# A Mamba block on eight cores: ternary weights through an int16 write on VectorE, and a fifth state given to GpSimd

## The chip, the cores and the metric

The kernel runs on the eight cores of one Trainium2 chip. Each core has five engines that run their own queues of instructions and wait for one another by semaphores: TensorE (PE in the rows), VectorE (DVE), ScalarE (ACT), GpSimd (POOL) and SyncE (SP), which issues the transfers. The metric is the device time of the slowest core, in microseconds (us). A run is timed several times; beside that one execution is recorded by the hardware profiler, and all rows come from that one.

## The reference

The input is x, four sequences of 1024 tokens with 512 channels. The block is `x = x + scan(layernorm(x))`, then `x = x + ffn(layernorm(x))`.

```python
# the scan: R = 64, 16 states n, delta and u per channel d, B and C per state
x_dbl = einsum('bld,ed->ble', x, W_xproj)            # dlt (64), B (16), C (16)
delta = softplus(einsum('blr,dr->bld', dlt, W_dt) + b_dt)
h = exp(delta * A) * h + delta * B * u               # one token after the other
y = einsum('bdn,bn->bd', h, C) + x * D

# the FFN: h = bitlinear(x, w_fc); h = gelu(h); bitlinear(h, w_proj)
def ternarize_weights(w):
    gamma = mean(abs(w))
    return sign(round(w / (gamma + EPS))) * gamma
def bitlinear(x, w):
    xn = layer_norm(x)
    return einsum('bsd,od->bso', absmax_quant(xn), ternarize_weights(w))
```

What matters here are two things: the sixteen recurrences in each of 512 channels, and the two weight matrices, each of which is divided by its mean magnitude, rounded and cut to -1, 0 or 1.

## The kernel before

Each core computes half a sequence, 512 tokens ("own"). The scan of a second half starts from a state that the first half leaves. So each core also takes the 512 tokens that lie ahead of its own (the "lead", zeros for a first half) and works out, for each of 16 states and 4 groups of 128 channels, the one start value `hst`. These are the 64 steps of the lead; the start value is a sum over tokens of three factors, so no scan is needed there.

**Stages.** Head (layer norm, projections, softplus and running sums of the lead), the 64 steps of the lead, 72 scans of the own half, the FFN in four tiles of 128 tokens. The projections and softplus of the own half, and the ternary form of the first weight matrix, have no stage of their own: their instructions stand between the steps of the lead. The second matrix is made ternary in the FFN, ahead of its first use.

**A step of the lead.** ScalarE raises `dsum` to a decay (`decay`, line 678, into a ring of eight buffers of the tile `da`; the ring shares its memory with the weights' tile, so its writes appear in rows as `w`). A second factor comes from TensorE or from GpSimd. TensorE makes a "fill" in PSUM (`by_diagonal`, line 951): the tile `dut` times a diagonal matrix of B, which GpSimd has made (`diagonal`, line 491). GpSimd instead makes a "product" (`direct`, line 505) of `work_lead` and of a row of B that a transfer has spread over all partitions (`b_wide`, in the tile `hh`). VectorE multiplies and sums both factors into `hst` in one instruction, line 1308 for a fill, line 1305 for a product. A product's decay goes into one single bank, `da_direct` (`decay_direct`, line 686, rows show it as `aux`), so the next of them may start only when VectorE has done the step of the one before:

```python
if k == 0:
    act.wait_ge(z_ready, ND)
else:
    act.wait_ge(step_done, step_of_direct[k - 1] + 1)
nc.scalar.activation(da_direct, dsum[:, a, 0:CH], ACT.Exp, scale=neg_a[:, a, n:n + 1]).then_inc(exp_ready, 1)
```

Products have four buffers (`pp`). Fills take turns in three PSUM banks (`dbu` and one half of `aux`); `da_direct` is the other half of `aux`. `POOL_STEPS` lists the steps that are GpSimd's: 16 of 64, four states by four channel groups.

**What sets the order.** Each engine runs its instructions in the order in which the code emits them. Every engine's code loops over the 64 steps, and the table `AT` says at which step an extra instruction stands: `dve_r0`, for instance, is the step ahead of which VectorE makes the first softplus edit. `DIAG_AT` does the same for GpSimd's diagonals. The extras on VectorE are the magnitudes of a part of the first weight piece (line 1228), `gamma` (1234 to 1240, which gives `inv_gam`), and for the own half `one_plus` (1189), `positive` (1203) and `add_ln` (1211); on GpSimd `correction` (472) and `du` (483); on ScalarE the other magnitudes (605), evacuations of PSUM (609, 632, 636, 672), absolute value and exponential of the softplus (641, 645), its logarithm (663).

**Ternary weights.** Both matrices lie as four pieces of 128x2048. GpSimd multiplies a piece by `inv_gam` and adds 1.5 * 2^23, which rounds it to an integer in fp32 (`round_weights`, line 311). Then either ScalarE takes the sign of it less that constant (`signs_on_act`, 316: pieces 0, 2, 4, 6), or VectorE subtracts and cuts in two instructions (`signs_on_dve`, 321 and 323: pieces 1, 3, 5, 7). The semaphores `rounded`, `tern_act` and `tern_dve` tell when.

**End of the lead.** After its last decay ScalarE makes scaled copies of `dut` (`scale_b`, line 698, four for a state), TensorE turns them into a fill of the own half (`by_transpose`, 959), and VectorE's scans (line 1334) use one such fill and one decay each. `bs`, the tile of the copies, has held the diagonals of the lead before.

**The FFN.** For a tile, VectorE finds the row maxima (1366, 1377), GpSimd turns them into scales by short chains of 128x1 operations (568 to 576, 582 to 586), VectorE scales (1371 for the first product, `quantise_h`, 1389, for the second), ScalarE rounds to a high half in f16 (826, 831), VectorE makes the low half (1395), TensorE multiplies both by the ternary weights (1069 and 1117), and ScalarE applies gelu (803, 814). GpSimd's four rounds of the second matrix stand between its chains.

Of the kernel before, what the change touches and what calls it, by code (L numbers as in the profile page):

```python
# [26 lines left out]
def build(nc, x_own, x_lead, wx_t, wdt_t, b_dt, a_log, d_param, w_pieces, out):  # L27
# [69 lines left out]
    SIGN_BY_DVE = (1, 3, 5, 7)  # L97
# [7 lines left out]
        pe_ut0=4, pe_ut1=5, pe_ut2=5, pe_ut3=7, pe_dc0=9, pe_dc1=10, pe_dc2=13, pe_dc3=14, pe_bt=18, pe_z0=22,  # L105
        pe_z1=22, pe_z2=22, pe_z3=26, pe_gamma=16, pe_dut0=52, pe_dut1=55, dve_r0=23, dve_z0=32, dve_r1=30, dve_z1=42,
        dve_gamma=15, abs0=9, abs0b=1, abs1=1, abs2=6, skip_dg=51, act_lead_dut0=0, act_lead_dut1=1, act_lead_dut2=2,
        act_lead_dut3=2, act_ut0=7, act_ut1=10, act_dc=18, act_bt=20, act_z0=26, act_e0=26, act_z1=28, act_e1=31,
        act_ln=37, act_dut0=57, act_dut1=62, abs3=1, round0=28, round1=39, round2=42, round3=52, sign0=37, sign1=30,
        sign2=55, sign3=53, corr0=41, corr1=42, du0=43, du1=58, ln0=37, ln1=48,  # L110
# [9 lines left out]
    DIAG_AT = [None, None, 4, 4, 9, 17, 22, 27, 27, 41, 43, 56]  # L120

    with ExitStack() as ctx:
# [122 lines left out]
        rounded = sem("rounded")  # L245
        clipped = sem("clipped")
        tern_dve = sem("tern_dve")
        tern_act = sem("tern_act")
# [1241 lines left out]
```

## Time and profile before

| | us |
|---|---|
| median of 3 runs (from 257.31 to 258.01) | 257.68 |
| the profiled execution's own time | 257.53 |
| its span, first to last instruction (core 4, the slowest) | 255.7 |
| busy in the span: PE / DVE / ACT / POOL | 226.9 / 214.4 / 199.5 / 162.4 |

The shares of busy time are means over stages with different limits. In the table of stretches, the lead is 32.60 to 97.80, the scans are 97.80 to 186.60, and the FFN follows. A number in brackets behind a row of a timeline is the idle time of that engine just before, and what ended it; xN says how many instructions a row holds.

### The profile page before, as it was taken

What the parts mean: (1) busy time and instruction counts of PE and PEld (TensorE: products, weight loads), DVE (VectorE), ACT (ScalarE), POOL (GpSimd) and SP (SyncE); (2) the same over time, 40 slices, a digit from 0 to 9 for tenths busy, and PEclk for the clock granted to TensorE, in tenths of its full rate; (3) what the DMA queues carried; (4) which work ended last, traced back from release to release, by engine and by line L of the source; (5) the groups of instructions that cost most, each with busy time, mean ns of one, the idle gap of its engine ahead of it and who ended that gap; (6) DMA issues with size and microseconds to landing.
All of it is one profiled execution on the core that took longest, in us unless ns stands there. A gap on an engine that the chain in (4) does not pass through costs nothing. (4 is left out here: it accounts for less than half of the span.)

```text
span 255.7 us, 4552 instructions; the slowest of 8 cores (252.7 to 255.7 us)
## 1 busy us (share of the span) xinstructions
PE 226.9 (89%) x1574; PEld 178.2 (70%) x1574; DVE 214.4 (84%) x360; ACT 199.5 (78%) x325; POOL 162.4 (64%) x184
## 2 busy tenths in 40 slices
PE   5878569999778996999999989988999978999995
PEld 5747468777777995889897877965754534555574
DVE  3569955977999989999999999999999899879431
ACT  2349896999979999999978959989428899885210
POOL 3014796999689504998989999988368882041000
PEclk9999968999999999799999999999999999999999
DMA  6898600000053289910000000000000000001101
GB/s 154 259 337 256 205 0 0 4 5 0 3 192 137 44 287 264 331 67 0 3 3 0 3 0 0 3 0 0 5 0 0 3 1 0 0 3 40 42 37 48
DMA packets 4672, 17.47 MB, mean 68 GB/s; under 512 B 1237, under 2 KB 1493, under 8 KB 2986
## 3 DMA queue, kind: packets, MB, share of 16 engines
q1 hardware_dynamic: 4650, 17.18, 21.4%
q8 instruction: 13, 0.21, 0.4%
q14 instruction: 9, 0.07, 0.1%
HBM read 16.09 MB, written 1.09 MB: 67 GB/s over the span
## 5 line engine op out<-in xcount | busy, mean ns | idle before, releaser
L547 POOL TENSOR_TENSOR pp<-hh,cb 128x512 f32<-128x512 f32 (+1 forms) x62 | 73.4, 1216 | 21.3 <-DVE hh L1334 20.2
L678 ACT ACTIVATE w<-delta,neg_a 128x512 f32<-128x512 f32 x64 | 45.3, 722 | 6.4 <-DVE hh L1334 6.4
L981 PE MATMUL y<-ident,pp 128*128 128x128 f32 x256 | 42.8, 286 | 6.6 <-POOL pp L547 4.0
L1334 DVE TENSOR_TENSOR_SCAN hh<-w,hst,aux 128x512 f32<-128x512 f32 (+1 forms) x40 | 42.8, 1100 | 1.4 <-PE aux L951 1.1
L981 PEld LDWEIGHTS y<-ident,pp 128*128 128x128 f32 x256 | 28.7, 143 | 15.9 <-POOL pp L547 11.7
L1334 DVE TENSOR_TENSOR_SCAN hh<-w,hst,dbu 128x512 f32<-128x512 f32 (+1 forms) x32 | 37.0, 1194 | 0.6 <-PE dbu L959 0.4
L951 PE MATMUL dbu<-bs,dut 128*128 128x128 f32 x256 | 34.1, 286 | 0.9 <-DVE w L1308 0.6
L951 PEld LDWEIGHTS dbu<-bs,dut 128*128 128x128 f32 x256 | 32.2, 201 | 3.1 <-issue 2.4
L698 ACT ACTIVATE bs<-dut,bt 128x512 f32<-128x512 f32 x48 | 34.3, 721 | 0.0
L678 ACT ACTIVATE w<-dsum,neg_a 128x512 f32<-128x512 f32 x48 | 31.5, 713 | 0.0
L1069 PE MATMUL y<-w,delta 128*128 128x512 f16 x128 | 29.4, 379 | 1.5 <-DVE delta L1395 1.5
L1117 PE MATMUL aux<-w,cb 128*128 128x512 f16 (+1 forms) x128 | 26.8, 352 | 0.0
L1308 DVE SCALAR_TENSOR_TENSOR w<-w,dbu 128x512 f32<-128x512 f32 x32 | 21.4, 681 | 3.3 <-PE dbu L951 3.2
L951 PE MATMUL aux<-bs,dut 128*128 128x128 f32 x128 | 18.2, 287 | 6.4 <-DVE w L1308 4.2
L1069 PEld LDWEIGHTS y<-w,delta 128*128 128x128 f16 x128 | 12.3, 98 | 15.1 <-DVE delta L1395 2.5
L951 PEld LDWEIGHTS aux<-bs,dut 128*128 128x128 f32 x128 | 16.5, 200 | 8.9 <-issue 6.5
L505 POOL TENSOR_TENSOR pp<-work_lead,hh 128x512 f32<-128x512 f32 x16 | 20.8, 1309 | 2.4 <-DVE pp L1305 2.3
L1117 PEld LDWEIGHTS aux<-w,cb 128*128 128x128 f16 x128 | 12.5, 98 | 9.0
L959 PE MATMUL aux<-ident,bs 128*128 128x128 f32 x104 | 16.6, 274 | 0.8 <-DVE hh L1334 0.6
L831 ACT ACTIVATE cb<-y 128x512 f16<-128x512 f32 x12 | 7.0, 592 | 10.9 <-PE y L1100 10.9
L959 PE MATMUL dbu<-ident,bs 128*128 128x128 f32 x88 | 14.4, 287 | 0.2 <-ACT bs L698 0.2
L491 POOL TENSOR_TENSOR bs<-ident,bt 128x512 f32<-128x512 f32 x12 | 12.5, 1052 | 3.2 <-ACT bt L636 3.2
(186 smaller groups left out, 451.8 us busy)
## 6 DMA issues: line engine op xcount, KB each, us to landing
cb<-in_w_pieces SPq DMA_DIRECT2D x4, 1024.0 KB, 10.5
cb<-c_dram SPq DMA_DIRECT2D x4, 1024.0 KB, 6.7
xl<-in_x_lead SPq DMA_DIRECT2D x4, 256.0 KB, 4.0
xo<-in_x_own SPq DMA_DIRECT2D x2, 512.0 KB, 9.0
hh<-b_dram SPq DMA_DIRECT2D x1, 1024.0 KB, 8.1
work_lead<-in_w_pieces SPq DMA_DIRECT2D x1, 1024.0 KB, 6.9
dsum<-in_w_pieces SPq DMA_DIRECT2D x1, 1024.0 KB, 11.2
xl<-in_w_pieces SPq DMA_DIRECT2D x1, 1024.0 KB, 13.2
```

What stands on the lines that cost most here:

```text
L491: nc.gpsimd.tensor_tensor(lead_dg[:, j] if c == LEAD else dg[:, j % 2], ident[:, :].unsqueeze(1).to_broadcast([P, NT, P]), bt[:, c, :, n:n ...
L505: nc.gpsimd.tensor_tensor(pp[:, k % 4], work[LEAD][:, a * CH:(a + 1) * CH], b_wide[:, n - DIRECT[0]], ALU.mult).then_inc(direct_done, 1)
L547: nc.gpsimd.tensor_tensor(pp[:, r % 4, lo:hi], hh[:, r % 4, lo:hi], cb[:, n // per, n % per * CH + lo:n % per * CH + hi], ALU.mult).then_i ...
L678: nc.scalar.activation(da[:, g % DA], source, ACT.Exp, scale=neg_a[:, a, n:n + 1]).then_inc(exp_ready, 1)
L698: nc.scalar.activation(bs[:, m % BS, t * D:(t + 1) * D], dut[:, OWN, t], ACT.Copy, scale=bt[:, OWN, t, n:n + 1]).then_inc(bs_ready, 1)
L951: i = nc.tensor.matmul(fill[bank_of(f)][:, t * P:(t + 1) * P], dut[:, c, t, a * P:(a + 1) * P], lead_dg[:, j, t] if c == LEAD else dg[:, j ...
L959: i = nc.tensor.transpose(fill[bank_of(f)][:, t * P:(t + 1) * P], bs[:, m % BS, t * D + a * P:t * D + (a + 1) * P], ident[:, :])
L981: i = nc.tensor.matmul(y[:, t, a * P:(a + 1) * P], pp[:, r % 4, t * P:(t + 1) * P], ident[:, :], is_transpose=True, start=(s == 0), stop=( ...
L1069: m = nc.tensor.matmul(zb[:, k], part[:, i, a * P:(a + 1) * P], w1[:, a, k * 512:(k + 1) * 512], start=(v == 0 and a == 0), stop=(v == 1 a ...
L1117: m = nc.tensor.matmul(acc[:, cols], part[:, i % 2, q * P:(q + 1) * P], w2[:, q, cols], start=(k == 0 and v == 0 and a == 0), stop=(k == H ...
L1308: nc.vector.scalar_tensor_tensor(da[:, i % DA], da[:, i % DA], 1.0, fill[bank_of(k)], ALU.mult, ALU.mult, accum_out=hst[:, s:s + 1]).then_ ...
L1334: nc.vector.tensor_tensor_scan(hh[:, r % 4, lo:hi], da[:, (STEPS + s) % DA, lo:hi], fill[bank_of(fill_of_own[r])][:, lo:hi], hst[:, s:s + ...
```

## The change

A weight piece is now multiplied by `inv_gam` in one instruction whose output is an int16, so that the write rounds it; the int16 lie in the memory of the f16 weights (`w_int`). In a second instruction VectorE cuts the integers to -1, 0 and 1 and writes f16 over them. The first is done by VectorE (`round_on_dve`) for six pieces and by ScalarE (`round_on_act`) for pieces 4 and 6, in the FFN; the second by VectorE for all eight. GpSimd's rounds and ScalarE's signs are gone.

A fifth state goes to GpSimd: 20 products, 44 fills and 11 diagonals instead of 16, 48 and 12. Its row of B needs a transfer of its own, 256 KB, which stands on SP's queue between that of the other four rows and the fourth weight piece. `POOL_STEPS`, `AT` and `DIAG_AT` have new numbers.

```diff
-    N_DIRECT = 4
+    N_DIRECT = 5
-    POOL_STEPS = [5, 6, 7, 9, 11, 13, 15, 19, 22, 26, 34, 37, 40, 42, 54, 62]
+    POOL_STEPS = [4, 5, 9, 11, 12, 15, 17, 19, 21, 25, 31, 36, 39, 40, 43, 50, 52, 55, 57, 62]
-    SIGN_BY_DVE = (1, 3, 5, 7)
+    ROUND_BY_ACT = (4, 6)
...
+        w_int = w[:, :, :].bitcast(I16)
...
-        b_wide = hh
+        b_wide = [hh[:, k] for k in range(ND)] + [bs[:, BS - 1, D * NT - CH:]]
...
-        def round_weights(pool, k, values):
-            nc.gpsimd.tensor_scalar(values, values, inv_gam[:, k // CG:k // CG + 1], ROUNDER, ALU.mult, ALU.add).then_inc(rounded, 1)
-        def signs_on_act(act, k, values):
-            act.wait_ge(rounded, k + 1)
-            nc.scalar.activation(w[:, k], values, ACT.Sign, bias=minus_rounder[:, :]).then_inc(tern_act, 1)
-        def signs_on_dve(dve, k, values):
-            dve.wait_ge(rounded, k + 1)
-            nc.vector.tensor_scalar(w[:, k], values, ROUNDER, 1.0, ALU.subtract, ALU.min).then_inc(clipped, 1)
-            dve.wait_ge(clipped, SIGN_BY_DVE.index(k) + 1)
-            nc.vector.tensor_scalar(w[:, k], w[:, k], -1.0, None, ALU.max).then_inc(tern_dve, 1)
+        def round_on_dve(dve, k):
+            dve.wait_ge(gam_ready, 4 * (k // CG) + 4)
+            nc.vector.tensor_scalar(w_int[:, k], raw[k], inv_gam[:, k // CG:k // CG + 1], None, ALU.mult).then_inc(rounded_dve, 1)
+        def round_on_act(act, k):
+            act.wait_ge(gam_ready, 4 * (k // CG) + 4)
+            nc.scalar.activation(w_int[:, k], raw[k], ACT.Copy, scale=inv_gam[:, k // CG:k // CG + 1]).then_inc(rounded_act, 1)
+        def clip_weights(dve, k):
+            dve.wait_ge(*rounding_of[k])
+            nc.vector.tensor_scalar(w[:, k], w_int[:, k], 1.0, -1.0, ALU.min, ALU.max).then_inc(ternary, 1)
...
-                sp.dma_start(b_wide[:, :, :].rearrange("p n t -> p (n t)"),
-                             b_dram.rearrange("n t -> (n t)").partition_broadcast(P)).then_inc(b_wide_in, 16)
+                sp.dma_start(hh[:, :, :].rearrange("p n t -> p (n t)"),
+                             b_dram[0:ND, :].rearrange("n t -> (n t)").partition_broadcast(P)).then_inc(b_wide_in, 16)
+                sp.dma_start(b_wide[ND], b_dram[ND, :].partition_broadcast(P)).then_inc(b_wide_in, 16)
...
-                scale_x(0)
-                scale_x(1)
-                pool.wait_ge(gam_ready, 8)
-                round_weights(pool, CG, raw[CG])
-                scale_x(2)
-                round_weights(pool, CG + 1, raw[CG + 1])
-                scale_x(3)
-                for k in range(CG + 2, WP):
-                    round_weights(pool, k, raw[k])
+                for i in range(TILES):
+                    scale_x(i)
...
                 low_x(3)
-                signs_on_dve(dve, CG + 1, raw[CG + 1])
+                clip_weights(dve, CG)
+                round_on_dve(dve, CG + 1)
+                clip_weights(dve, CG + 1)
                 quantise_h(1)
                 low_h(0, 0)
                 low_h(0, 1)
-                signs_on_dve(dve, CG + 3, raw[CG + 3])
+                clip_weights(dve, CG + 2)
+                round_on_dve(dve, CG + 3)
+                clip_weights(dve, CG + 3)
```

Of the numbers of `AT`, those that the prediction speaks of: on VectorE `dve_r0` 23 to 25 and `dve_z0` 32 to 28, the rounds at 21, 25, 36 and 52, the clips at 22, 30, 57 and 62, the magnitudes of the first piece from 9 and 1 to 5 and 0; on ScalarE the magnitudes of the others from 1, 6 and 1 to 0, 0 and 5, the exponential's steps from 26 to 25, the evacuations of the own `dut` from 57 and 62 to 54 and 56.

VectorE, in the lead just after gamma. Line 1305 is a step of a product, 1308 one of a fill, 1189 is the softplus edit. Before:

```order
L1240 RECIPROCAL inv_gam<-gam_eps 128x1
L1305 SCALAR_TENSOR_TENSOR pp,hst<-pp,aux 128x512
L1308 SCALAR_TENSOR_TENSOR w,hst<-w,dbu 128x512 x2
L1308 SCALAR_TENSOR_TENSOR w,hst<-w,aux 128x512
L1305 SCALAR_TENSOR_TENSOR pp,hst<-pp,aux 128x512
L1308 SCALAR_TENSOR_TENSOR w,hst<-w,dbu 128x512 x2
L1305 SCALAR_TENSOR_TENSOR pp,hst<-pp,aux 128x512
L1189 TENSOR_SCALAR dut<-xl 128x1024
```

And now, the same place, where 1294 is a step of a product, 1297 one of a fill, 1176 the edit, 312 the round and 322 the clip:

```order
L1227 RECIPROCAL inv_gam<-gam_eps 128x1
L1294 SCALAR_TENSOR_TENSOR pp,hst<-pp,aux 128x512
L1297 SCALAR_TENSOR_TENSOR w,hst<-w,dbu 128x512
L312 TENSOR_SCALAR w<-cb,inv_gam 128x2048
L1294 SCALAR_TENSOR_TENSOR pp,hst<-pp,aux 128x512
L322 TENSOR_SCALAR w<-w 128x2048
L1297 SCALAR_TENSOR_TENSOR w,hst<-w,dbu 128x512
L1297 SCALAR_TENSOR_TENSOR w,hst<-w,aux 128x512
L1297 SCALAR_TENSOR_TENSOR w,hst<-w,dbu 128x512
L312 TENSOR_SCALAR w<-cb,inv_gam 128x2048
L1176 TENSOR_SCALAR dut<-xl 128x1024
```

Between gamma and the edit there were eight steps; now there are six, and two rounds and a clip. Gamma itself stands four steps later than before.

ScalarE at the end of the lead, with what an instruction waits for: 678 is a decay of a fill's step, 686 one of a product's, 672 evacuates the own `dut`, 698 is a scaled copy for the own half. Before:

```order
L678 ACTIVATE w<-dsum,neg_a 128x512 [waits step_done] x11
L686 ACTIVATE aux<-dsum,neg_a 128x512 [waits step_done]
L316 ACTIVATE w<-cb,minus_rounder 128x2048 [waits rounded]
L678 ACTIVATE w<-dsum,neg_a 128x512 [waits step_done] x2
L672 ACTIVATE dut<-y 128x1024 [waits dut_full]
L678 ACTIVATE w<-dsum,neg_a 128x512 [waits step_done] x5
L672 ACTIVATE dut<-y 128x1024 [waits dut_full]
L686 ACTIVATE aux<-dsum,neg_a 128x512 [waits step_done]
L678 ACTIVATE w<-dsum,neg_a 128x512 [waits step_done]
L698 ACTIVATE bs<-dut,bt 128x512 [waits dut_ready,fill_done]
```

And now, where 666 and 674 are the two decays, 660 the evacuation and 688 the copy:

```order
L660 ACTIVATE dut<-y 128x1024 [waits dut_full]
L666 ACTIVATE w<-dsum,neg_a 128x512 [waits step_done]
L674 ACTIVATE aux<-dsum,neg_a 128x512 [waits step_done]
L660 ACTIVATE dut<-y 128x1024 [waits dut_full]
L666 ACTIVATE w<-dsum,neg_a 128x512 [waits step_done]
L674 ACTIVATE aux<-dsum,neg_a 128x512 [waits step_done]
L666 ACTIVATE w<-dsum,neg_a 128x512 [waits step_done] x4
L674 ACTIVATE aux<-dsum,neg_a 128x512 [waits step_done]
L666 ACTIVATE w<-dsum,neg_a 128x512 [waits step_done]
L688 ACTIVATE bs<-dut,bt 128x512 [waits dut_ready,fill_done]
```

The last ten decays held two of a product's steps, at 54 and 62; now they hold three, at 55, 57 and 62, each of which waits for the step of the one before. The sign pass of a weight piece that stood among them is gone, and the evacuations stand earlier.

VectorE in the FFN, from the scalings of tile 0 (1389) to those of tile 1; 1395 is a low half. Before:

```order
L1395 SCALAR_TENSOR_TENSOR delta<-dbu,delta 128x512
L321 TENSOR_SCALAR w<-dsum 128x2048
L323 TENSOR_SCALAR w<-w 128x2048
L1377 TENSOR_REDUCE tiny<-cb 128x1 x2
L1379 TENSOR_REDUCE tiny<-tiny 128x1
L1380 TENSOR_SCALAR tiny<-tiny 128x1
L1383 RECIPROCAL tiny<-tiny 128x1
L1389 TENSOR_SCALAR bs<-cb,tiny 128x1024 x2
```

And now, with the same instructions at 1384, 1366 and 1378:

```order
L1384 SCALAR_TENSOR_TENSOR delta<-dbu,delta 128x512
L322 TENSOR_SCALAR w<-w 128x2048
L312 TENSOR_SCALAR w<-dsum,inv_gam 128x2048
L322 TENSOR_SCALAR w<-w 128x2048
L1366 TENSOR_REDUCE tiny<-cb 128x1 x2
L1368 TENSOR_REDUCE tiny<-tiny 128x1
L1369 TENSOR_SCALAR tiny<-tiny 128x1
L1372 RECIPROCAL tiny<-tiny 128x1
L1378 TENSOR_SCALAR bs<-cb,tiny 128x1024 x2
```

A pair became clip, round, clip, between the same neighbours. On GpSimd the four rounds that stood between its chains have nothing in their place.

## Rows read from the trace of the kernel before

**Rows 1.** Stretches of core 4: window, length, busy per engine, PE clock, DMA share, GB/s.

```profile
32.60:97.80 65.20, 57.83 (x430) 52.19 (x430) 54.23 (x145) 60.63 (x90) 47.90 (x35) 0.95 0.22 72
97.80:186.60 88.80, 81.08 (x632) 69.88 (x633) 86.53 (x91) 76.80 (x124) 77.56 (x67) 0.98 0.14 44
186.60:253.50 66.90, 64.02 (x366) 36.85 (x364) 51.10 (x85) 42.63 (x77) 25.82 (x60) 1.00 0.03 13
```

**Rows 2.** Waits of VectorE in the lead: for what, total us, times, longest.

```profile
DVE w L1308 <- PE dbu L951: 3.2, 8, 1.0
DVE dut L1189 <- ACT xl L645: 3.0, 1, 3.0
DVE w L1308 <- PE aux L951: 2.3, 4, 1.8
DVE pp L1305 <- ACT aux L686: 1.6, 2, 0.8
```

**Rows 3.** Timeline of VectorE in the lead: start, us, instruction.

```profile
52.51 0.68 DVE L1308 SCALAR_TENSOR_TENSOR w<-w,dbu 128x512 f32<-128x512 f32 x1
...
53.11 0.68 DVE L1308 SCALAR_TENSOR_TENSOR w<-w,aux 128x512 f32<-128x512 f32 x1
...
59.28 1.37 DVE L1189 TENSOR_SCALAR dut<-xl 128x1024 f32<-128x1024 f32 x1 [3.05 <-ACT xl L645]
...
65.03 1.22 DVE L321 TENSOR_SCALAR w<-cb 128x2048 f16<-128x2048 f32 x1
66.29 0.69 DVE L323 TENSOR_SCALAR w<-w 128x2048 f16<-128x2048 f16 x1
66.90 0.69 DVE L1189 TENSOR_SCALAR dut<-xl 128x1024 f32<-128x1024 f32 x1
```

**Rows 4.** Timeline of GpSimd in the lead.

```profile
58.12 1.99 POOL L311 TENSOR_SCALAR cb<-cb,inv_gam 128x2048 f32<-128x2048 f32 x1
```

**Rows 5.** Groups of VectorE in the lead: busy us, mean ns, idle before.

```profile
L1228 DVE TENSOR_REDUCE wsum<-cb 128x1 f32<-128x1024 f32 x2 | 2.4, 1213 | 0.0
```

**Rows 6.** Groups of GpSimd in the lead.

```profile
L505 POOL TENSOR_TENSOR pp<-work_lead,hh 128x512 f32<-128x512 f32 x16 | 20.8, 1309 | 2.4 <-DVE pp L1305 2.3
...
L311 POOL TENSOR_SCALAR cb<-cb,inv_gam 128x2048 f32<-128x2048 f32 x4 | 7.9, 1981 | 0.0
L472 POOL TENSOR_TENSOR dut<-xl,dut 128x1024 f32<-128x1024 f32 x2 | 4.7, 2372 | 2.5 <-DVE dut L1189 2.5
```

**Rows 7.** Groups of ScalarE in the lead.

```profile
L316 ACT ACTIVATE w<-cb,minus_rounder 128x2048 f16<-128x2048 f32 x2 | 4.0, 1993 | 0.0
...
L672 ACT ACTIVATE dut<-y 128x1024 f32<-128x1024 f32 x2 | 2.0, 1012 | 0.0
```

**Rows 8.** Timelines of ScalarE, TensorE and VectorE at the lead's end.

```profile
77.41 6.85 ACT L678 ACTIVATE w<-dsum,neg_a 128x512 f32<-128x512 f32 x11
...
93.99 2.57 ACT L698 ACTIVATE bs<-dut,bt 128x512 f32<-128x512 f32 x4
...
96.61 1.09 PE L959 MATMUL dbu<-ident,bs 128*128 128x128 f32 x8
...
97.84 1.28 DVE L1334 TENSOR_TENSOR_SCAN hh<-w,hst,dbu 128x512 f32<-128x512 f32 x1
```

**Rows 9.** Transfers of the page: KB each, median us from issue to landing.

```profile
hh<-b_dram SPq DMA_DIRECT2D x1, 1024.0 KB, 8.1
```

**Rows 10.** Timeline of TensorE in the FFN.

```profile
210.25 1.90 PE L1069 MATMUL y<-w,delta 128*128 128x512 f16 x8 [1.28 <-DVE delta L1395]
...
217.16 0.63 PE L1100 MATMUL dbu<-ident,bs 128*128 128x128 f32 x4 [0.69 <-issue]
```

**Rows 11.** Timeline of VectorE in the FFN.

```profile
204.82 4.78 DVE L1389 TENSOR_SCALAR bs<-cb,tiny 128x1024 f32<-128x1024 f32 x2
...
215.04 1.42 DVE L1389 TENSOR_SCALAR bs<-cb,tiny 128x1024 f32<-128x1024 f32 x2
```

**Rows 12.** Timeline of GpSimd in the FFN.

```profile
204.70 1.97 POOL L311 TENSOR_SCALAR xl<-xl,inv_gam 128x2048 f32<-128x2048 f32 x1
206.65 2.40 POOL L311 TENSOR_SCALAR spare<-spare,inv_gam 128x2048 f32<-128x2048 f32 x1
```

**Rows 13.** Timeline of ScalarE in the FFN.

```profile
206.38 0.58 ACT L826 ACTIVATE delta<-dbu 128x512 f16<-128x512 f32 x1
```

More of the change, by code:

```diff
@@ L10 @@
 F16 = mybir.dt.float16
+I16 = mybir.dt.int16
 P = 128
@@ L104, in build @@
     AT = dict(
[L105 to L110, printed above, removed]
+        pe_ut0=5, pe_ut1=5, pe_ut2=5, pe_ut3=6, pe_dc0=8, pe_dc1=9, pe_dc2=10, pe_dc3=11, pe_bt=19, pe_z0=25, pe_z1=25,
+        pe_z2=26, pe_z3=28, pe_gamma=17, pe_dut0=51, pe_dut1=51, dve_r0=25, dve_z0=28, dve_r1=30, dve_z1=40,
+        dve_gamma=19, abs0=5, abs0b=0, abs1=0, abs2=0, skip_dg=31, act_lead_dut0=0, act_lead_dut1=0, act_lead_dut2=2,
+        act_lead_dut3=2, act_ut0=7, act_ut1=10, act_dc=17, act_bt=21, act_z0=25, act_e0=25, act_z1=30, act_e1=30,
+        act_ln=36, act_dut0=54, act_dut1=56, abs3=5, round0=21, round1=25, round2=36, round3=52, sign0=22, sign1=30,
+        sign2=57, sign3=62, corr0=38, corr1=42, du0=45, du1=53, ln0=34, ln1=47,
     )
@@ L244, in build @@
         gam_ready = sem("gam_ready")
[L245 to L248, printed above, removed]
+        rounded_dve = sem("rounded_dve")
+        rounded_act = sem("rounded_act")
+        ternary = sem("ternary")
         skip_dg_ready = sem("skip_dg_ready")
@@ L285, in build @@
         ABS_BY_ACT = [k for k in range(CG) if k not in ABS_BY_DVE]
-        SIGN_BY_ACT = [k for k in range(WP) if k not in SIGN_BY_DVE]
-        tern_of = [(tern_dve, SIGN_BY_DVE.index(k) + 1) if k in SIGN_BY_DVE else (tern_act, SIGN_BY_ACT.index(k) + 1)
-                   for k in range(WP)]
+        ROUND_BY_DVE = [k for k in range(WP) if k not in ROUND_BY_ACT]
+        rounding_of = [(rounded_act, ROUND_BY_ACT.index(k) + 1) if k in ROUND_BY_ACT else (rounded_dve, ROUND_BY_DVE.index(k) + 1)
+                       for k in range(WP)]
         PROD_BY_POOL = [r for r in range(RUNS) if r not in PROD_BY_DVE]
@@ L504, in direct @@
                         pool.wait_ge(delta_ready, ND)
-                    nc.gpsimd.tensor_tensor(pp[:, k % 4], work[LEAD][:, a * CH:(a + 1) * CH], b_wide[:, n - DIRECT[0]],
+                    nc.gpsimd.tensor_tensor(pp[:, k % 4], work[LEAD][:, a * CH:(a + 1) * CH], b_wide[n - DIRECT[0]],
                                             ALU.mult).then_inc(direct_done, 1)
@@ L526, in _ @@
                             du(OWN, p)
-                    for j in range(CG):
-                        if i == AT[f"round{j}"]:
-                            pool.wait_ge(gam_ready, 4)
-                            round_weights(pool, j, raw[j])
                     for j, at in enumerate(DIAG_AT):
@@ L745, in _ @@
                     for j in range(CG):
-                        if j in SIGN_BY_ACT and i == AT[f"sign{j}"]:
-                            signs_on_act(act, j, raw[j])
+                        if j in ROUND_BY_ACT and i == AT[f"round{j}"]:
+                            round_on_act(act, j)
                     for p in range(PAIRS):
@@ L1059, in z @@
                         if k == 0:
-                            for j in range(ND):
-                                pe.wait_ge(*tern_of[j])
+                            pe.wait_ge(ternary, ND)
                     if k == 0:
@@ L1104, in project @@
                     if i == 0:
-                        pe.wait_ge(*tern_of[CG + k])
+                        pe.wait_ge(ternary, CG + k + 1)
                     if k == 0 and i == 1:
@@ L1285, in _ @@
                     for j in range(CG):
-                        if j in SIGN_BY_DVE and i == AT[f"sign{j}"]:
-                            signs_on_dve(dve, j, raw[j])
+                        if j not in ROUND_BY_ACT and i == AT[f"round{j}"]:
+                            round_on_dve(dve, j)
+                        if i == AT[f"sign{j}"]:
+                            clip_weights(dve, j)
                     for p in range(PAIRS):
```

26 lines of the change are left out of this document (12 added, 14 removed).

## The prediction

> **What bounds the kernel now.** I read the busy shares of three stretches first [rows 1]. Between 97.80 and 186.60 us (the 72 scans) VectorE is busy 86.53 of 88.80 us: it bounds the stretch, and the change touches nothing that it runs there. Between 32.60 and 97.80 (the lead's 64 steps) no engine is full: ScalarE 60.63, TensorE 57.83, VectorE 54.23, GpSimd 47.90 of 65.20. From 186.60 on (the FFN) TensorE is busy 64.02 of 66.90. So the change has to be priced in the lead, where four engines hand one another one step after the other, and in the FFN at TensorE's two gaps.
>
> The lead ends when VectorE has its 64th step, so I read next what VectorE waits for there [rows 2]: 5.5 us for TensorE's fills (3.2 and 2.3), 3.0 for ScalarE's exponential (one wait), 1.6 for ScalarE's decays of GpSimd's steps. That is 10.1 of the 10.97 us in which it is idle; the other 54.23 is its own work. GpSimd is on nobody's list: VectorE never waited for one of its 16 products.
>
> Then single rows of VectorE [rows 3]. Steps follow one another every 0.60 us (52.51 to 53.11). A ternary pair of before stands at 65.03: the 2048-wide fp32 subtract takes 1.22, the 16-bit clip 0.69, and VectorE is back at 66.90, 1.87 later; from the clip's start to the next instruction it is 0.61. The same softplus edit costs 0.69 at 66.90 and 1.37 at 59.28. The slow one ran while GpSimd rounded a weight piece from 58.12 to 60.11 [rows 4], and ended 0.54 after that: VectorE stood still until GpSimd had done. This speaks against the change, which puts more such instructions on VectorE while GpSimd works. The Trainium skill has it as a rule: "SBUF — State Buffer", section "SBUF: two separate sides", says that VectorE and GpSimd share a port pair under an exclusive lock, so that a VectorE operation in a fast mode and a GpSimd one wait each other out. The 1.37 beside 0.69 agrees; what it could do here is rival B.
>
> **The lead, term by term.**
> Ternary on VectorE: before, two pieces took a pair each there. Now four do, a round (fp32 in, int16 out) and a clip (int16 in, f16 out). No row shows an int16. The nearest are the subtract and the clip of the same width: 1.87 a pair, so two more pairs are +3.7. The other end, if an int16 falls to the pace of VectorE's plain reductions [rows 5], 1024 elements in 1.21, is 2.4 for each of the eight: rival C. I take the near rows. In the Trainium skill, "VectorE: DVE Perf Modes", section "The perf-mode tier table", lists 693 ns for a 16-bit tensor_scalar of 2048 and 1227 for fp32; the rows have 690 and 1220, and by it the sum would be the same if an int16 counts as any 16-bit type.
>
> Softplus wait: one_plus was at step 23 and waited 3.0 for ScalarE [rows 2]. It now stands at step 25, behind a pair and a round: about two steps and 2.5 us of work more ahead of it, so -3.0. ScalarE's own order there is a step earlier. Late next is the correction of GpSimd that follows: `positive` stood at step 32 and stands at 28, nine steps behind became three, with GpSimd's products in front. I put +0.7 on that wait, half a product [rows 6]; its ends are 0 and a whole correction, 2.4 (about two products).
>
> Fills and decays: 44 fills instead of 48 take four off TensorE, at 1.09 each by the row of one fill [rows 8], that is 4.4 of 57.83; ScalarE loses two sign passes, 4.0 of 60.63 [rows 7]; GpSimd loses four rounds (7.9) and a diagonal and gains four products of 1.31 [rows 6], about 3.7 less. All three get lighter and VectorE heavier, so the 7.1 us of waits for fills and ScalarE's decays should shrink. But the early ones (the longest is 1.8) come from the first steps, where TensorE has yet to build its lead, and the new table has four of GpSimd's products in the first twelve steps where five stood, so one fill more there. I take -1.0; the ends are -5.5 (all fill waits gone) and +2.0 (denser products make ScalarE's single bank for their decays a wait more often: 0.8 longest before, two or three more of them).
>
> Port: before, eight instructions of VectorE in the lead work on SBUF alone (two each of the subtract, the clip, the softplus edit, the add of the logarithm), and the one at 59.28 lost 0.7, and I allow the other seven 0.5 together, which the rows do not separate. Now there are twelve, at the same mean 0.15: +0.5. The ends are -0.5 (the round at 58.12 is gone) and +3.8 (rival B).
>
> Tail: at the end ScalarE has to give the last decays and four scaled copies before TensorE can make the first scan's fill. Before, ScalarE ran eleven decays in one go (6.85, 0.61 each), was at the copies at 93.99, and TensorE at the fill at 96.61; the scan began at 97.84, level with VectorE's last step. Now GpSimd's steps lie at 50, 52, 55, 57 and 62. Their decays share one bank, so ScalarE's for step 55 has to wait until VectorE has done 52. From there ScalarE needs nine decays (5.5), an evacuation (1.0 [rows 7]), four copies (2.4) and TensorE 0.7 until the first scan may start: 9.6. VectorE needs eleven steps (6.7) and two clips (1.2): 7.9. The scan then starts 1.7 late, less the 0.2 which it waits already and what the copies overlap: +1.1. Ends 0 and +1.7.
>
> The rest of the lead I put at nothing. The magnitudes at step 0 are the same instructions earlier, under the wait for the first sums. The new 256 KB on SP's queue ahead of the fourth weight piece is a quarter of one that took 8.1 us [rows 9], about 2.0, but that piece's magnitude moved from step 1 to step 5, some 4 us later; without that cover it would be 2.0 on the gamma and the rounds.
>
> Lead: 3.7 - 3.0 + 0.7 - 1.0 + 0.5 + 1.1 = +2.0. The scans behind it are VectorE's own pace: 0.
>
> **The FFN.** TensorE waits 1.28 for VectorE's low part before it goes on at 210.25 [rows 10], so it had been done with the tile before at 208.97. VectorE had two scalings that took 4.78 together instead of 1.42 [rows 11], and they ran under GpSimd's two back-to-back rounds, 204.70 to 209.05 [rows 12]. Those are gone. The scalings then end at 206.2; the low part has to wait for ScalarE's high part until 206.96 [rows 13] and is done at 207.6, before TensorE wants it: the 1.28 goes. VectorE now does clip, round, clip (2.5) instead of a pair (1.9) ahead of the next tile's maximum, but starts them 2.6 earlier (207.6 instead of about 210.2). Of the second gap (0.69 at 217.16) about half should go, as VectorE's low part comes earlier but ScalarE's high part not. That is -1.6, and -1.5 with a little for the extra clip; ends -0.8 (the late clip or round holds up a later part) and -2.0 (both gaps). From 217.16 TensorE has no idle that VectorE could add to, unless round and clip of the last piece (1.9) delay a low part past its two steps of slack.
>
> Sum: 257.53 (the profiled execution's own time; its span is 255.7, the 1.8 around it unchanged) + 2.0 - 1.5 = 258.0. The median of the runs is 257.68, so this is 0.1% above it; what a measurement can tell from no change is about 0.3%, 0.8 us.
>
> **Rivals.**
> A, faster: the relief of three engines does more. Fill and decay waits fall by 3.3 instead of 1.0, and the tail does not show because the last products, not ScalarE, are what VectorE waits for. Lead: 3.7 - 3.0 + 0.7 + 0.5 - 3.3 = -1.4; with -1.5 this is 254.6. For it: nobody waited for GpSimd, and ScalarE, the busiest engine, loses most. Against it: ScalarE's wait for the single bank (five product steps in the last fourteen) cannot be lifted by a lighter ScalarE.
> B, slower: the port. Each round and clip meets a product half done, as at 59.28. With GpSimd busy three quarters of the lead and a product of 1.31, that is 0.48 for each of eight: 3.8 instead of 0.5, 261.3. If the clips follow a round straight and only the four rounds meet one, at 0.65, it is 2.6: 260.1. It decides from 0.3 a piece on. Against it: the subtracts of before lost under 0.1 each, at 65.03.
> C, slower: the int16 form runs at 2.4 in the lead for round and clip, (1.15 + 1.8) x 4 = 11.8 more: about 269.8.
> D, slower: the FFN's 4.78 was not GpSimd's, and the 1.28 stays: 259.5.
>
> **How the numbers follow.** Forecast 0.38 (its own range 256.9 to 258.5), A 0.32, B 0.20, C 0.05, D 0.05. Faster by over 0.3% is A, 0.32; within is the forecast, 0.38; slower is B, C and D, 0.30. The range leaves out C, the upper part of B and what A could bring beyond its sum: 254.5 to 260.7.
>
> **What would show it.** Rounds at 1.2 and clips at 0.69 in VectorE's rows (else C); more than 0.3 over that, with a GpSimd product beside it, is B. The 3.0 wait gone from the softplus edit, and something under 1 for the correction. The first scan waiting 1 us or more for ScalarE's copies or TensorE's fill: if not, the tail was wrong. In the FFN the scalings at 1.42 and no gap of TensorE near 209; if they still take over 3, D. The forecast is wrong if the lead ends before 97 or after 101 us.

## The result, and the profile after

The changed kernel takes 259.42 us (median of 4 runs, 259.32 to 259.73) against 257.55 for the kernel before in the same comparison: a ratio of 1.0073, 95% interval 1.0055 to 1.0090. It is slower by 0.7%, some 1.9 us. The forecast was no change, 258.0; the time lies within the range, on its slower side.

Page of the kernel after, part 1, busy us of each engine over its span of 257.7:

```profile
PE 225.0 (87%) x1542; PEld 176.5 (68%) x1542; DVE 217.0 (84%) x366; ACT 195.7 (76%) x323; POOL 152.8 (59%) x178
```

GpSimd lost 9.6 us of work and VectorE gained 2.6. The stretches tell where time went. The three windows are those of [rows 1] on the slowest core of this run, core 6: the lead from the end of the head's running sums (32.70 before, 32.89 now) until the first scan, the scans, the FFN.

```profile
32.60:101.27 68.67, 56.21 (x398) 50.06 (x398) 60.39 (x149) 55.95 (x86) 47.10 (x34) 0.93 0.21 66
101.27:190.42 89.15, 81.02 (x636) 70.17 (x634) 86.45 (x91) 77.21 (x125) 77.57 (x67) 0.98 0.15 46
190.42:255.54 65.12, 63.80 (x366) 36.87 (x364) 47.73 (x87) 42.43 (x77) 17.18 (x56) 1.00 0.04 13
```

The lead is 68.67 instead of 65.20, +3.5; the scans +0.35; the FFN 65.12 instead of 66.90, -1.8. In the lead VectorE (third busy column) went from 54.23 to 60.39, +6.2, and its idle time from 10.97 to 8.28, -2.7: 6.2 - 2.7 is the 3.5.

**VectorE's waits in the lead after**, to be laid beside [rows 2]: for what, total us, times, longest.

```profile
DVE w L1297 <- ACT w L666: 2.5, 3, 1.0
DVE w L1297 <- PE dbu L939: 1.7, 4, 0.8
DVE hh L1323 <- PE dbu L947: 1.3, 1, 1.3
DVE pp L1294 <- ACT aux L674: 1.0, 2, 0.8
DVE w L1297 <- PE aux L939: 0.8, 1, 0.8
DVE delta L1190 <- POOL dut L471: 0.7, 1, 0.7
```

The 3.0 of the softplus edit is gone. Fills fell from 5.5 to 2.5, but 2.5 of waiting for ordinary decays is new. The third row is the tail: the first scan waits 1.3. The last row is the correction, 0.7.

**VectorE's timeline**, single instructions of the lead (start, us), with [rows 3] the thing to compare:

```profile
53.28 1.51 DVE L312 TENSOR_SCALAR w<-cb,inv_gam 128x2048 int16<-128x2048 f32 x1
...
55.31 1.15 DVE L322 TENSOR_SCALAR w<-w 128x2048 f16<-128x2048 int16 x1
...
68.66 2.10 DVE L1198 TENSOR_TENSOR delta<-delta,xl 128x1024 f32<-128x1024 f32 x1
...
71.90 3.39 DVE L312 TENSOR_SCALAR w<-cb,inv_gam 128x2048 int16<-128x2048 f32 x1
...
89.08 1.58 DVE L312 TENSOR_SCALAR w<-cb,inv_gam 128x2048 int16<-128x2048 f32 x1
...
101.31 2.45 DVE L1323 TENSOR_TENSOR_SCAN hh<-w,hst,dbu 128x512 f32<-128x512 f32 x2 [1.28 <-PE dbu L947]
```

Three of the rounds take 1.51, 3.39 and 1.58 where an undisturbed one takes 1.28 (experiment 6), a clip 1.15 instead of 0.69, the add of the logarithm 2.10 instead of the 1.22 which it takes undisturbed. On GpSimd stood, at that time:

```profile
68.64 1.04 POOL L490 TENSOR_TENSOR bs<-ident,bt 128x512 f32<-128x512 f32 x1
69.64 2.25 POOL L504 TENSOR_TENSOR pp<-work_lead,hh 128x512 f32<-128x512 f32 x1
71.86 2.35 POOL L482 TENSOR_TENSOR xl<-delta,ut 128x1024 f32<-128x1024 f32 x1
...
85.98 2.37 POOL L482 TENSOR_TENSOR xl<-delta,ut 128x1024 f32<-128x1024 f32 x1 [6.50 <-DVE delta L1198]
```

The product at 69.64 took 2.25 instead of 1.28: it began while VectorE's add (68.66 to 70.76) had the port, and got going when that ended. The add had itself waited, for GpSimd's diagonal ahead of it (68.64 to 69.68). GpSimd's product of delta and u, which needs the add's result, followed behind that product at 71.86; 0.04 later VectorE came to its third round, which ended at 75.29, 1.08 after GpSimd's 74.21. It is the pattern of the row at 59.28 before, at its full length. What lies over the undisturbed durations sums to 4.0 on this core, against 1.2 before (0.68 at 59.28 and 0.5 elsewhere): +2.8. (The expectations below reckon with 1.22 for a round, and so with 4.2.)

This bears on the rule of "SBUF — State Buffer", section "SBUF: two separate sides" of the Trainium skill, that an operation holding the port pair keeps the other engine out for its whole length: the trace agrees on both sides, 3.39 for VectorE beside a product of 2.35, 2.25 for GpSimd beside an add of 2.10.

**The tail.** ScalarE's copies, and what TensorE waited for:

```profile
97.92 2.54 ACT L688 ACTIVATE bs<-dut,bt 128x512 f32<-128x512 f32 x4
```

```profile
100.51 1.09 PE L947 MATMUL dbu<-ident,bs 128*128 128x128 f32 x8 [2.22 <-ACT bs L688]
```

VectorE's last step ended at 100.0 us and the scan began at 101.31; before [rows 8] there was 0.1 between them.

**The FFN.** VectorE, TensorE and ScalarE, answering [rows 10, 11 and 13]:

```profile
208.12 1.42 DVE L1378 TENSOR_SCALAR bs<-cb,tiny 128x1024 f32<-128x1024 f32 x2
...
210.81 0.69 DVE L1384 SCALAR_TENSOR_TENSOR delta<-dbu,delta 128x512 f16<-128x512 f32 x1 [1.27 <-ACT delta L816]
```

```profile
207.43 7.07 PE L1056 MATMUL y<-w,delta 128*128 128x512 f16 x32
...
219.20 0.63 PE L1087 MATMUL dbu<-ident,bs 128*128 128x128 f32 x4 [0.38 <-issue]
```

```profile
210.20 0.58 ACT L816 ACTIVATE delta<-dbu 128x512 f16<-128x512 f32 x1
```

The scalings take 1.42 instead of 4.78. VectorE now waits for ScalarE's high half, and TensorE runs 32 products in one go where it had stopped for 1.28. The other gap is 0.38 instead of 0.69.

**TensorE's clock.** The rows above are those of the slowest core, and its clock was not that of most others. While VectorE stood at the third round, TensorE waited 3.11 us for it to free a bank. On cores 3 and 6 the clock then fell to its lower level, 1.2 GHz (a granted clock of 0.50 to 0.53 from 78 to 84 us); on cores 5 and 7 it fell for a shorter time (0.61 from 78 to 81), and on cores 0, 1, 2 and 4 it stayed at 1.00 behind the same idle time. Core 6, then core 0:

```profile
76.64 1.13 PE L939 MATMUL dbu<-bs,dut 128*128 128x128 f32 x8 [3.11 <-DVE w L1297]
...
80.21 3.76 PE L939 MATMUL dbu<-bs,dut 128*128 128x128 f32 x16 [1.10 <-DVE w L1297]
```

```profile
77.13 1.13 PE L939 MATMUL dbu<-bs,dut 128*128 128x128 f32 x8 [3.11 <-DVE w L1297]
...
80.70 2.02 PE L939 MATMUL dbu<-bs,dut 128*128 128x128 f32 x16 [1.54 <-DVE w L1297]
```

Sixteen matmuls took 3.76 instead of 2.02, and cores 3 and 6 are the two with a span of 257.7; the others have 256.0 to 256.2. Half of that difference is there at the lead's end (101.3 against 100.5 on cores 0, 1, 2 and 4), half comes in the scans. In the kernel before, the slowest core had a granted clock of 0.50 from 34 to 40 us. Yet the clock is not what made the changed kernel slower: among the cores with 0.87 from 32 to 45 us and 1.00 from 45 to 96, the first scan began at 96.16 to 96.57 before (cores 1, 2, 3 and 5) and begins at 100.42 to 100.57 now (cores 0, 1, 2 and 4).

### The profile page after: what moved, and what is told of

Read it like the earlier page. It is cut to its first block and busy times, and to the rows that moved or that the text cites. A ratio compares the mean times of both kernels' runs of the same rounds, so it can differ in the third digit from the quotient of the medians.

```text
span 257.7 us, 4482 instructions; the slowest of 8 cores (256.0 to 257.7 us)
## 1 busy us (share of the span) xinstructions
PE 225.0 (87%) x1542; PEld 176.5 (68%) x1542; DVE 217.0 (84%) x366; ACT 195.7 (76%) x323; POOL 152.8 (59%) x178
## 5 line engine op out<-in xcount | busy, mean ns | idle before, releaser
L666 ACT ACTIVATE w<-delta,neg_a 128x512 f32<-128x512 f32 x64 | 44.7, 711 | 6.4 <-DVE hh L1323 6.3
L939 PE MATMUL dbu<-bs,dut 128*128 128x128 f32 x240 | 33.1, 291 | 7.4 <-DVE w L1297 7.0
L939 PEld LDWEIGHTS dbu<-bs,dut 128*128 128x128 f32 x240 | 30.9, 205 | 10.5 <-issue 9.8
L666 ACT ACTIVATE w<-dsum,neg_a 128x512 f32<-128x512 f32 x44 | 29.1, 709 | 0.0
L504 POOL TENSOR_TENSOR pp<-work_lead,hh 128x512 f32<-128x512 f32 x16 | 22.6, 1427 | 3.0 <-DVE pp L1294 3.0
L1297 DVE SCALAR_TENSOR_TENSOR w<-w,dbu 128x512 f32<-128x512 f32 x30 | 20.1, 682 | 3.9 <-ACT w L666 1.9
L674 ACT ACTIVATE aux<-dsum,neg_a 128x512 f32<-128x512 f32 x20 | 13.6, 682 | 11.2 <-DVE pp L1294 11.1
L939 PE MATMUL aux<-bs,dut 128*128 128x128 f32 x112 | 17.0, 301 | 2.8 <-DVE w L1297 1.7
L939 PEld LDWEIGHTS aux<-bs,dut 128*128 128x128 f32 x112 | 15.6, 213 | 4.3 <-issue 3.0
L577 POOL TENSOR_TENSOR tiny<-tiny,inv_f 128x1 f32<-128x1 f32 x4 | 1.2, 293 | 23.8 <-ACT bs L811 23.8
## 6 DMA issues: line engine op xcount, KB each, us to landing
xl<-in_x_lead SPq DMA_DIRECT2D x4, 256.0 KB, 4.0
```

The lines of the kernel that those rows point to most:

```text
L504: nc.gpsimd.tensor_tensor(pp[:, k % 4], work[LEAD][:, a * CH:(a + 1) * CH], b_wide[n - DIRECT[0]], ALU.mult).then_inc(direct_done, 1)
L666: nc.scalar.activation(da[:, g % DA], source, ACT.Exp, scale=neg_a[:, a, n:n + 1]).then_inc(exp_ready, 1)
L939: i = nc.tensor.matmul(fill[bank_of(f)][:, t * P:(t + 1) * P], dut[:, c, t, a * P:(a + 1) * P], lead_dg[:, j, t] if c == LEAD else dg[:, j ...
L1297: nc.vector.scalar_tensor_tensor(da[:, i % DA], da[:, i % DA], 1.0, fill[bank_of(k)], ALU.mult, ALU.mult, accum_out=hst[:, s:s + 1]).then_ ...
```

## The experiments

Times are medians; the ratio is to the kernel before, measured on the same chip, with its 95% interval. The changed kernel itself was timed once, in the comparison above, so a difference to it is clear only where the intervals of the ratios (its own is 1.0055 to 1.0090) lie apart. Rows are of each run's slowest core, with the line numbers of its own kernel. For some runs the lead is also given at equal clock: from the first step to the first scan, on the cores with a granted clock of 0.87 from 32 to 45 us and 1.00 from 45 to 96. In the changed kernel that is 66.05 to 66.25 us. Two theories were set against each other for the lead. P: what VectorE loses at the port is lost at the lead's end. Q: the denser products and ScalarE's single bank set the lead's length, and VectorE's losses are covered.

**1. The FFN part alone.** On the kernel before:

```diff
-                pool.wait_ge(gam_ready, 8)
-                round_weights(pool, CG, raw[CG])
...
+                for i in range(TILES):
+                    scale_x(i)
...
-                signs_on_dve(dve, CG + 1, raw[CG + 1])
+                clip_weights(dve, CG)
+                round_on_dve(dve, CG + 1)
+                clip_weights(dve, CG + 1)
```

> The kernel before, with the second matrix alone made ternary the new way (in the FFN: no rounds on GpSimd, clips on VectorE, pieces 4 and 6 rounded by ScalarE); the lead is as before. Theory (the FFN's gain is the end of GpSimd's two rounds beside the scalings, and stands by itself): the scalings fall from 4.78 to 1.42, TensorE's gap of 1.28 goes, about 1.7 less, 255.8. Rival (the gain comes from the other phase in which the changed lead hands over to the FFN): no change, 257.5.

255.41 us, ratio 0.991 (0.988 to 0.994). Its scalings, and its only gap of TensorE in that place:

```profile
204.38 1.42 DVE L1402 TENSOR_SCALAR bs<-cb,tiny 128x1024 f32<-128x1024 f32 x2
```

```profile
215.45 0.63 PE L1113 MATMUL dbu<-ident,bs 128*128 128x128 f32 x4 [0.37 <-issue]
```

Its FFN stretch, cut as above, is as short as that of the changed kernel:

```profile
186.67:251.80 65.13, 63.84 (x366) 36.94 (x364) 47.74 (x87) 42.40 (x77) 17.12 (x56) 1.00 0.03 13
```

The FFN's gain, 1.8, stands by itself; what the run gained beyond it (2.4 in all by the medians, 1.9 between the two profiled executions) is not explained by this stretch. This kernel beats both.

**2. The third round past GpSimd's product.** `round2=36` to `40`.

> The changed kernel with one number changed: the round of the third piece ahead of step 40 instead of 36, past GpSimd's product of delta and u for the own half, beside which it took 3.39 instead of 1.22. Theory P: that round takes 1.2 to 1.6 and the lead ends about 1.8 earlier, 257.6. Rival Q: VectorE gets its steps no sooner, since ScalarE and GpSimd are late by themselves, so 259.0 to 259.4.

259.49 us, ratio 1.006 (1.004 to 1.008): no gain. But the trace shows no clean test:

```profile
74.60 2.21 DVE L312 TENSOR_SCALAR w<-cb,inv_gam 128x2048 int16<-128x2048 f32 x1
...
88.81 2.18 DVE L312 TENSOR_SCALAR w<-cb,inv_gam 128x2048 int16<-128x2048 f32 x1
```

The round met another product (2.21), the fourth round, which came at another time, lost more than before (2.18 instead of 1.58), and fills were waited for longer:

```profile
DVE w L1297 <- PE dbu L939: 3.3, 6, 1.0
```

Of 4.0 at the port, 3.4 were left. TensorE's clock came in as well: it idled 3.67 us on the slowest core, and then the granted clock was 0.50 to 0.74 from 81 to 84 us on all eight cores. The run could not tell P from Q.

**3. GpSimd's product of delta and u cut short.** This leaves out most of that product:

```diff
+                    if c == OWN:
+                        few = slice(g * 2 * CH, g * 2 * CH + 16)
+                        nc.gpsimd.tensor_tensor(work[c][:, few], delta[:, c, 2 * g, 0:16], ut[:, c, 2 * g, 0:16], ALU.mult).then_inc(du_ready, 1)
+                        return
```

> The changed kernel with GpSimd's two products of delta and u for the own half cut to 16 columns, which leaves out most of that product; all else, and its order, stays. Theory P (VectorE stood 2.2 at the port beside the first of them): the round at step 36 takes 1.2 instead of 3.39, and the lead ends about 2.0 earlier, 257.4. Rival Q (what VectorE gains there it waits for fills and decays later): less than 0.5, 259.0 or more.

256.51 us, ratio 0.995 (0.992 to 0.997): 2.9 less than the changed kernel. The third round, and the first scan:

```profile
72.47 1.28 DVE L312 TENSOR_SCALAR w<-cb,inv_gam 128x2048 int16<-128x2048 f32 x1
...
98.30 2.45 DVE L1327 TENSOR_TENSOR_SCAN hh<-w,hst,dbu 128x512 f32<-128x512 f32 x2 [1.17 <-PE dbu L951]
```

P, against Q. The 2.9 is more than the 2.1 of that round. Part of it goes with the clock, which fell on no core between 75 and 90 us here; at equal clock the lead is 63.60 to 63.88, about 2.4 shorter. The run also takes some 4.7 us of work off GpSimd, which may help elsewhere too, so it does not by itself size the port.

**4. Two rounds into GpSimd's empty stretch.** `round2=36` to `45`, `round3=52` to `46`, and nothing left out.

> The changed kernel with two numbers changed: the rounds of the third and fourth piece ahead of steps 45 and 46 instead of 36 and 52. There GpSimd has nothing to do for some 6 us in the changed kernel's trace. Theory P (the port): both rounds take 1.2 to 1.3 instead of 3.39 and 1.6 to 1.8, 2.5 to 2.75 less on VectorE, and most of it reaches the lead's end: 257.0, at or under the kernel before. Rival Q' (as where the one round was moved to step 40: what VectorE gains it waits for TensorE's fills): 258.8 to 259.4.

257.70 us, ratio 1.000 (0.999 to 1.002): 1.7 less than the changed kernel.

```profile
79.42 1.28 DVE L312 TENSOR_SCALAR w<-cb,inv_gam 128x2048 int16<-128x2048 f32 x1
...
81.22 1.28 DVE L312 TENSOR_SCALAR w<-cb,inv_gam 128x2048 int16<-128x2048 f32 x1
...
89.71 0.69 DVE L1297 SCALAR_TENSOR_TENSOR w<-w,dbu 128x512 f32<-128x512 f32 x1 [1.58 <-PE dbu L939]
```

Both rounds take 1.28, so 2.4 us come back on VectorE. Two thirds of it reach the end by the medians; at equal clock the lead is 64.85 to 64.87, 1.2 to 1.4 shorter, so half. Between 73 and 90 us TensorE idles 1.54 at a stretch at most, instead of 3.11, and its clock stays at 1.00 from 75 to 93 us on all eight cores. A new wait for a fill (1.58) takes part of the rest. Two numbers of a table make up nearly all of the 1.9 that the change had cost. P holds, with a share of Q.

**5. The rounds on ScalarE.** `ROUND_BY_ACT = (4, 6)` to `(0, 1, 2, 3, 4, 6)`.

> The changed kernel, with the four rounds of the lead on ScalarE at the same steps; the clips stay on VectorE. Theory P (VectorE waits for GpSimd at the port): VectorE loses four rounds (4.6) and their waits (2.9 of the 4.2 lost in the lead); ScalarE gets 7.6 more and has 12.7 idle there, but the round at step 52 (1.9) falls into the tail, so about 2.5 less, 257.0. Rival Q (the denser products and ScalarE's single bank for their decays set the lead's length): ScalarE is later still, 259.4 or more.

258.19 us, ratio 1.002 (1.000 to 1.004), 1.2 better than the changed kernel, half of what P had said. Its lead, same columns as the stretches above:

```profile
32.60:100.80 68.20, 55.71 (x401) 49.21 (x402) 52.98 (x145) 63.56 (x90) 44.24 (x34) 0.95 0.20 67
```

VectorE falls to 52.98, and ScalarE, at 63.56 of 68.20, is now the one most waited for: 7.2 us of VectorE's waits in the lead. Both theories missed: VectorE's relief was paid for on the next engine.

**6. Ternary alone.** The changed kernel with four states for GpSimd and the tables of before:

```diff
-    N_DIRECT = 5
+    N_DIRECT = 4
-    POOL_STEPS = [4, 5, 9, 11, 12, 15, 17, 19, 21, 25, 31, 36, 39, 40, 43, 50, 52, 55, 57, 62]
+    POOL_STEPS = [5, 6, 7, 9, 11, 13, 15, 19, 22, 26, 34, 37, 40, 42, 54, 62]
...
+        act_ln=37, act_dut0=57, act_dut1=62, abs3=1, round0=30, round1=37, round2=53, round3=55, sign0=30, sign1=37,
+        sign2=53, sign3=55, corr0=41, corr1=42, du0=43, du1=58, ln0=37, ln1=48,
```

> The changed kernel's ternary weights (round and clip as a pair ahead of steps 30, 37, 53 and 55) with four states for GpSimd and every other number of the kernel before: 16 products, 48 fills, its table. Theory (the ternary pairs are the harm in the lead: two more pairs, 3.7, and waits at the port, with GpSimd's four rounds gone; the first step and the tail as before): lead +3 to +5, FFN -1.7, so 258.9 to 260.9. Rival (the fifth state with its table is the harm): the lead ends no later than before, 256.0 or less.

258.35 us, ratio 1.001 (0.998 to 1.003), below the theory's range and above the rival's.

```profile
L312 DVE TENSOR_SCALAR w<-cb,inv_gam 128x2048 int16<-128x2048 f32 x4 | 5.1, 1282 | 0.0
...
L322 DVE TENSOR_SCALAR w<-w 128x2048 f16<-128x2048 int16 x4 | 2.8, 694 | 0.1
```

Here the eight instructions take 7.9 with nothing lost at the port; in the changed kernel they took 11.0:

```profile
L312 DVE TENSOR_SCALAR w<-cb,inv_gam 128x2048 int16<-128x2048 f32 x4 | 7.8, 1939 | 0.0
...
L322 DVE TENSOR_SCALAR w<-w 128x2048 f16<-128x2048 int16 x4 | 3.2, 805 | 0.0
```

So VectorE's ternary work in the lead is 4.0 more than the 3.9 of before and, at these steps, loses nothing at the port; with four states and these steps it ends even, the FFN's gain paying for it. The fifth state with its tables, and the port loss that comes with them, is the rest: 1.1 by the medians, 1.7 by the two ratios. Experiment 4 has the fifth state too and, with two rounds moved, the same ratio as this run (1.000 and 1.001). So it is the place of the rounds that costs, and the fifth state brings no gain to be seen. The fifth state with the ternary weights of before was not run.

**7. The tail.** `POOL_STEPS` ending in 45, 47, 49, 54, 62 instead of 50, 52, 55, 57, 62.

> The changed kernel with GpSimd's last five steps at 45, 47, 49, 54 and 62 instead of 50, 52, 55, 57 and 62. Theory (the tail: ScalarE's last decays wait for the single bank one after another, and the scaled copies come late): the first scan's wait falls from 1.28 to about 0.2, 258.3. Rival (with seven fills in a row at the end, at TensorE's pace of 0.89 a fill against VectorE's 0.61, the same time is waited for fills): 259.4.

258.96 us, ratio 1.006 (1.003 to 1.009): 0.5 less by the medians, which the interval does not tell from no change.

```profile
91.40 0.69 DVE L1297 SCALAR_TENSOR_TENSOR w<-w,dbu 128x512 f32<-128x512 f32 x1 [2.33 <-PE dbu L939]
...
101.16 2.45 DVE L1323 TENSOR_TENSOR_SCAN hh<-w,hst,dbu 128x512 f32<-128x512 f32 x2
```

The first scan no longer waits, as the theory of the single bank says, but VectorE now waits 2.33 for a fill. Most of that is the clock: TensorE, after waiting 2.35 for GpSimd, ran at a granted clock of 0.50 from 87 to 90 us on this core; on core 2, at 1.00, the same fill is waited for 0.70. At equal clock the lead is 65.86 to 65.90, 0.2 to 0.4 shorter. Between theory and rival: little of the tail's price comes back.

**8. Both.** The edits of 4 and 7 together.

> The same two rounds ahead of steps 45 and 46, and GpSimd's last steps at 45, 47, 49, 54 and 62 as in the run of that edit alone, which by itself brought about 0.5. Theory (port and tail are two separate prices): 2.5 and 0.5 to 1.2 add up, 256.0 to 256.6. Rival (the products now stand in GpSimd's empty stretch and the rounds meet them there): the rounds take 1.6 or more each, 258.0 or more.

259.44 us, ratio 1.006 (1.005 to 1.008). The time is the rival's, for another reason: the rounds take 1.50 and 1.28, where it wanted 1.6 or more, yet all of the gain is gone.

```profile
91.67 0.69 DVE L1297 SCALAR_TENSOR_TENSOR w<-w,dbu 128x512 f32<-128x512 f32 x1 [4.66 <-PE dbu L939]
```

```profile
86.17 3.68 PE L922 MATMUL y<-ident,xl 128*128 128x128 f32 x16 [2.35 <-POOL xl L482]
```

TensorE's transposes of the own delta-u product stand at a fixed step (51) of its queue. They waited 2.35 for GpSimd, then took 3.68, and the fills behind them came late. The 3.68 is the clock: in experiment 4 the same sixteen matmuls take 1.97. Here TensorE had idled 2.70 and, one fill later, 2.35, and on all eight cores the granted clock was 0.50 to 0.65 from 84 to 90 us. The first fill behind took 1.92, where a fill takes 1.06 in the rows at the higher clock. So some 2.6 of the 4.66 is TensorE at its lower clock, and what VectorE saved before is lost in it.

**9. The first magnitude.** `abs0b=0` to `1`.

> The changed kernel with the first magnitude of VectorE back ahead of step 1 instead of step 0. Theory (it delays the first step, and all that follows, by its 1.2): the first step comes 1.2 earlier and most of that is kept at the lead's end, about 1.0 less, 258.4. Rival (VectorE waits for the third fill anyway, and what it gets at the start it loses there): no change, 259.4.

259.36 us, ratio 1.005 (1.004 to 1.007). The rival. The third step, in this run and in the changed kernel:

```profile
35.71 0.69 DVE L1297 SCALAR_TENSOR_TENSOR w<-w,aux 128x512 f32<-128x512 f32 x1 [0.75 <-PE aux L939]
```

```profile
35.96 0.69 DVE L1297 SCALAR_TENSOR_TENSOR w<-w,aux 128x512 f32<-128x512 f32 x1 [0.76 <-PE aux L939]
```

Both wait the same for the fill, and the 0.25 between them is there already when the sums of the head end (30.31 and 30.56 at their start). The prediction's zero for this edit holds.

**10. The softplus wait alone.** On the kernel of experiment 1, `dve_r0=23` to `27`.

> The kernel before with the second matrix alone made ternary the new way, as in the run of that edit alone (255.4), and the first softplus edit of VectorE ahead of step 27 instead of 23. Theory (the 3.0 wait was VectorE's own stall, and four steps of work cover it): the wait falls under 0.6 and 1.5 to 2.5 of it reaches the lead's end, 253.4. Rival (GpSimd's correction and what follows it come later, and the wait appears there): 255.4.

255.64 us, ratio 0.991 (0.987 to 0.994), as without the edit (255.41). The edit's wait is gone from VectorE, but a fill is waited for just ahead of it:

```profile
58.92 0.69 DVE L1321 SCALAR_TENSOR_TENSOR w<-w,aux 128x512 f32<-128x512 f32 x1 [2.09 <-PE aux L964]
```

```profile
55.19 2.74 PE L925 MATMUL y<-dc,wdt 128*128 128x512 f32 x6
57.76 1.05 PE L964 MATMUL aux<-bs,dut 128*128 128x128 f32 x8
```

TensorE makes the softplus's own input at that time (2.74), and the fill stands behind it. Two engines were late together, and the trace of before put it down to the one which came last. Neither the theory nor the rival named TensorE.

## Why the prediction was wrong in one step

- **Ternary work, +3.7**: 7.9 for eight undisturbed instructions against 3.9 before is +4.0. An int16 keeps the pace of a 16-bit type here, 694 ns for the clip. "VectorE: DVE Perf Modes", section "The perf-mode tier table" of the Trainium skill, lists 693 for a bf16 tensor_scalar of this length; the trace agrees with that for an int16 as well.
- **Softplus wait, -3.0**: gone, as said, and the 0.7 on the correction is 0.7. But experiment 10 shows that this wait had TensorE behind it, so the sum booked more than the wait was worth alone; in the changed kernel it was filled with rounds.
- **Fills and decays, -1.0**: 7.1 became 6.0 (2.5, 1.7, 1.0 and 0.8), -1.1. The size is right, the make-up not: 2.5 of it is waiting for ordinary decays, queued on ScalarE behind those of the single bank (ScalarE's own wait for VectorE's product steps in the lead went from 3.6 to 11.1). That the size is right is luck in part. The 5.5 of fills was read on a core whose clock was 0.50 from 34 to 40 us, and the early waits (1.8 the longest) came from that more than from a lead that TensorE had yet to build: core 6 of the same trace, at 1.00 throughout the lead, waited 2.7 for its fills, 0.6 the longest.

```profile
ACT aux L674 <- DVE pp L1294: 11.1, 6, 4.3
```

- **Port, +0.5**: the step that failed. It is +2.8. The mean of 0.15 was taken over eight instructions of which one met GpSimd at length; it was carried over as if meetings were chance. Where each engine stands when the other arrives decides them: the third round came two steps behind the add that releases GpSimd's 2.35 us product, on all eight cores (3.38 to 3.39). The outcome is rival B's in kind. Its sum of 3.8 for eight was not far off (the eight lost 3.1), but by luck: it had each lose 0.48, and one lost 2.11, two rounds and a clip 0.23 to 0.46, four nothing. Experiments 3 and 4 show the price by taking the meetings away. A pair of cores of the kernel before shows it too, at a granted clock of 0.99 and 1.00 from 32 to 45 us: on core 0 the softplus edit took 3.41, on core 6 it took 1.38, and the lead of core 0 was 1.2 longer (63.95 and 62.71).

```profile
57.09 3.41 DVE L1189 TENSOR_SCALAR dut<-xl 128x1024 f32<-128x1024 f32 x1 [3.05 <-ACT xl L645]
```

- **Tail, +1.1**: +1.2 (1.28 against 0.1). Shown by experiment 7, which also shows that it could not simply be collected.
- **Scans, 0**: +0.35 on the slowest core, and that goes with the clock, not with the change: on the cores with a granted clock of 0.99 or 1.00 in the scans, they took 88.4 in either kernel.
- **FFN, -1.5**: -1.8, for the reason given, shown by experiment 1 where nothing else changed.

The terms of the lead as measured (4.0, -3.0, 0.7, -1.1, 2.8, 1.2) sum to 4.6, the lead itself grew by 3.5. Durations overlap a little (a step's row is 0.68 long and the next follows after 0.61), so that sums of them run high; the rest of this difference stays open.

So the lead came to +3.5 instead of +2.0, the FFN to -1.8 instead of -1.5. The range held the time; the forecast case did not: the lead ended at 101.3, past the 101 that the prediction had named as a sign of being wrong, and the round of 3.39 beside a GpSimd product is the sign that it had named for B. The chances were set with the forecast at 0.38 and B at 0.20; the row at 59.28, and core 0 of the same trace with 3.41, should have moved weight to B. Rivals A, C and D are out: the lead is longer, the clip runs at 694 ns, and the 1.28 is gone.
